# Two-layer transformer block on one core: layer 1's first expert weights, routing rows and last stores moved into the softmax stage, sigmoid tiles in a new order

**Profiler page.** How to read it: one execution, slowest core, us unless ns; L and a number is a source line. 1 busy time by engine, 2 the same in 40 slices (tenths; PEclk the granted TensorE clock), 3 DMA queues, 4 the chain that set the end, 5 groups by cost and what they waited for, 6 DMA issues and landing times. The chain is left out here.

```text
span 1255.2 us, 22357 instructions
## 1 busy us (share of the span) xinstructions
PE 1065.5 (85%) x7844; PEld 648.8 (52%) x7844; DVE 739.5 (59%) x1644; ACT 747.6 (60%) x1121; POOL 551.5 (44%) x744
## 2 busy tenths in 40 slices
PE   2499999569999664999999999999999248999997
PEld 2333333247777452455455545545555136778785
DVE  6123221057877625678878787777773035776766
ACT  1378888355555312677777777777776145555553
POOL 1146565366555312133444344333223258656564
PEclk9999999779999855799999899999999679999999
DMA  5511110353365329688888788888770174434343
GB/s 148 201 51 43 41 45 20 99 158 116 116 181 183 111 95 303 196 248 241 241 238 239 221 248 228 248 232 254 222 217 8 51 219 144 112 116 123 116 122 94
DMA packets 148348, 197.42 MB, mean 157 GB/s; under 512 B 34553, under 2 KB 115546, under 8 KB 148186
## 3 DMA queue, kind: packets, MB, share of 16 engines
q1 hardware_dynamic: 127084, 184.98, 47.3%
q0 software_dynamic: 21152, 11.01, 5.2%
HBM read 123.00 MB, written 72.74 MB: 156 GB/s over the span
## 5 line engine op out<-in xcount | busy, mean ns | idle before, releaser
L873 ACT ACTIVATE a_probs<-a_duo 128x1024 f32<-128x1024 f32 x256 | 261.7, 1025 | 83.0 <-PE a_duo L806 82.1
L1277 POOL TENSOR_TENSOR f_hid_lo<-f_hid,f_hid_hi 128x512 fp32r<-128x512 f32 (+1 forms) x168 | 216.7, 1292 | 142.1 <-ACT f_hid_hi L1249 142.1
L720 POOL DMA_DIRECT2D scr_y1c<-a_y x256 | 126.7, 504 | 260.2 <-DVE a_y L900 247.9
L924 DVE TENSOR_REDUCE a_part<-a_duo 128x2 f32<-128x1024 f32 (+3 forms) x256 | 215.7, 855 | 16.2 <-PE a_duo L781 14.6
L917 DVE CUSTOM_DVE_ANT_0 a_band_sum<-a_duo,a_rel_raw 128x256 f32<-128x256 f32 (+2 forms) x320 | 131.4, 448 | 91.7 <-PE a_duo L781 64.7
L532 ACT ACTIVATE a_probs<-a_duo 128x1024 f32<-128x1024 f32 x192 | 147.8, 814 | 34.5 <-PE a_duo L490 32.9
L869 ACT ACTIVATE a_rel<-a_rel_ps 128x384 f32<-128x384 f32 x246 | 120.4, 489 | 58.5 <-PE a_rel_ps L768 45.0
L821 PE MATMUL a_acc_ps<-a_probs,a_v 128*32 128x256 f32 x2048 | 148.2, 397 | 0.1
L768 PE MATMUL a_rel_ps<-emb_all,a_q 24*128 24x384 f32 x247 | 114.6, 464 | 25.6 <-ACT a_rel L869 10.3
L1403 DVE TENSOR_TENSOR f_hid<-f_u,f_share 128x512 f32<-128x512 f32 (+1 forms) x168 | 116.3, 692 | 29.1 <-POOL f_hid_lo L1277 7.4
L479 POOL TENSOR_TENSOR a_probs<-a_probs,const 128x256 f32<-128x256 f32 x128 | 95.3, 765 | 85.2 <-ACT a_probs L532 85.1
(11 more groups left out here) (210 smaller groups left out, 1945.4 us busy)
## 6 DMA issues: line engine op xcount, KB each, us to landing
scr_rel<-a_rel SPq DMA_DIRECT2D x128, 384.0 KB, 3.6
a_rel_raw<-scr_rel SPq DMA_DIRECT2D x128, 384.0 KB, 4.4
f_share<-scr_cw SPq DMA_DIRECT2D x144, 128.0 KB, 3.0
f_share<-scr_cw SPq DMA_DIRECT2D x44, 256.0 KB, 3.2
f_raw<-in_w SPq DMA_DIRECT2D x33, 192.0 KB, 3.4
scr_y1c<-a_y POOLq DMA_DIRECT2D x256, 8.0 KB, 3.6
f_share<-scr_cw SPq DMA_DIRECT2D x20, 192.0 KB, 2.9
f_share<-scr_cw SPq DMA_DIRECT2D x16, 224.0 KB, 3.0
```

Of the source, the lines that this page charges most:

```text
L720: pool.dma_start(scr["y1c"][w, b, head, :, at:at + QUARTER], ys[32 * (2 * hd + c) + HD * w:32 * (2 * hd + c) + HD * (w + 1), h % 2, :]).th ...
L873: act.activation(probs[:, n % KEPT, :], bank_pair("t", n)[:], ACT.Exp, scale=SCALE).then_inc(exp_done, 1)
L924: ins = dve.tensor_reduce(part[:, h % 2, x, :, j % 4], both[:, :, lo * P:hi * P], AX.X, ALU.max, negate=True)
L1277: pool.tensor_tensor(hid_lo[0:m, n % 4, :], hid[0:m, n % 2, :], f32(hid_hi[0:m, n % 4, :]), ALU.subtract).then_inc(lo_ready, 1)
```

**Old kernel.**

- median of 3 runs: 1256.85 us (1256.82 to 1257.79)
- profiled execution: own time, span: 1257.0 us, 1255.2 us
- TensorE (PE) busy: 1065.5 us, 85%
- ScalarE (ACT) busy: 747.6 us, 60%
- VectorE (DVE) busy: 739.5 us, 59%
- GpSimd (POOL) busy: 551.5 us, 44%
- mean granted TensorE clock: 0.929 of full speed

**Task.**

```python
xn = layernorm(x)                                    # layer 0
Q, K, V = heads(xn) * sign(bv_q), * sign(bv_k), * sign(bv_v)
attn0 = where(causal, sigmoid(Q @ K.T * SCALE * 4), 0) @ V
cw = top-4 routing weights over 32 experts           # tokens x experts
ffn0 = sum_e cw[:, e] * ((silu(xn@w1[e]+b1[e]) * (xn@w3[e]+b3[e])) @ w2[e] + b2[e]) + shared(xn)
x = x + attn0 + ffn0

xn = layernorm(x)                                    # layer 1
q, k, v = heads(xn @ Wq.T), heads(xn @ Wk.T), heads(xn @ Wv.T)
att = softmax((q @ k.T + rel_pos(q, pos_emb_k)) * hd**-0.5)
attn1 = (att @ v) @ Wproj.T
cw = top-4 routing weights over 16 experts, normalised
ffn1 = sum_e cw[:, e] * ((silu(xn@gate[e].T) * (xn@up[e].T)) @ down[e].T) + shared(xn)
out = x + attn1 + ffn1
```

**Patch.**

- Sigmoid attention: the key tiles of a half go in a mixed order (`UPPER`, `LOWER`), values are issued every second slot, for two slots, with a lag of 4.
- Softmax attention: the maxima's row moves from row 24 to row 31 of each group of 32, so contractions go over 31 or 32 rows (the rows between are zero in q). Its probabilities partly lie in `xn` and `yT`.
- Routing weights of layer 1 are turned two token tiles at a time in the transposes of the maxima, from half 23 of 32 on, and stored, and the first four shares loaded, before the stage ends.
- While the softmax stage runs, from the fifth turn of its loop on, POOL loads and splits the weights of layer 1's first 7 chunks, one of the three factors (896 columns) per turn, in an unused part of `cwT`; the expert stage loads the other 18 in six groups.
- The last two sums are stored by SP, and the stores of sums are waited for in the next stage, ahead of the loads that read them. In layer 1 the split of `wproj` moves behind chunk 7.

```diff
-    HELD, LAG = 9, 3
+    HELD, LAG = 9, 4
+    UPPER, LOWER = (0, 7, 1, 6, 2, 5, 3, 4), (0, 3, 1, 2)
...
-            return (pair, 1, i) if i < NB else (pair, 0, i - NB)
+            return (pair, 1, UPPER[i]) if i < NB else (pair, 0, LOWER[i - NB])
...
-                                            start=(kt == 0), stop=(kt == 4 * x + 2 * c + 1))
+                                            start=(kt == 0), stop=(kt == (4 if x else 1 + c)))
...
             valued = 0
             for n in range(SLOTS + LAG):
                 if n < SLOTS:
                     scores(n)
-                if n >= HELD:
+                if n >= HELD and n % 2 == 1:
                     while valued <= n - LAG:
                         values(valued)
                         valued += 1
...
-    MROW = K3
+    KEYROWS = 31
+    MROW = KEYROWS
...
+def share_out(weights, scr, sp, share, n):
+
+    ti, c = n // len(weights.layer.chunks), n % len(weights.layer.chunks)
+    for e, a, b in weights.owners(c):
+        row = scr["cw"][e:e + 1, ti * CH:(ti + 1) * CH]
+        sp.dma_start(share[a:b, n % SHARES, :], bass.AP(row.tensor, row.offset, [[0, b - a], [1, CH]])).then_inc(weights.share_loaded[n % SHARES], 16)
+
...
+def weights_loaded(weights, d, eng, stage, step):
+
+    k, slots = weights.layer.index, len(stage)
...
+    yield
+    for i, (m, a, b) in enumerate(weights_pieces(weights, step)):
+        if i >= slots:
+            eng.wait_ge(weights.lo_ready, i - slots + 1)
+        to = stage[i % slots][:, 0:b - a]
+        if m == 2:
+            eng.dma_start(to.rearrange("p (c n) -> p c n", n=D),
+                          d[f"w2_{k}"][a:b].rearrange("(c p) n -> p c n", p=P)).then_inc(weights.loaded[i % slots], 16)
+        else:
+            eng.dma_start(to, d[f"w{2 * m + 1}_{k}"][:, a:b]).then_inc(weights.loaded[i % slots], 16)
+        yield
+
+
+def weights_split(weights, eng, stage, step):
+
+    slots = len(stage)
+    for i, (m, a, b) in enumerate(weights_pieces(weights, step)):
+        eng.wait_ge(weights.loaded[i % slots], 16 * (i // slots + 1))
+        eng.tensor_copy(weights.hi[m][:, a:b], stage[i % slots][:, 0:b - a]).then_inc(weights.hi_ready, 1)
+        yield
+        eng.wait_ge(weights.hi_ready, i + 1)
+        eng.tensor_tensor(weights.lo[m][:, a:b], stage[i % slots][:, 0:b - a], f32(weights.hi[m][:, a:b]),
+                          ALU.subtract).then_inc(weights.lo_ready, 1)
+        yield
...
-        probs = tile("probs", [P, KEPT, T])
+        more = tile("probs", [P, KEPT - 4, T])
+        probs = [flat(sb["xn"])[:, 0:T], flat(sb["xn"])[:, T:2 * T], sb["yT"][:, 0:T], sb["yT"][:, T:2 * T]] + [more[:, i, :] for i in range(KEPT - 4)]
...
+        def y_store(eng, h, done):
+            pair, x = h // 2, h % 2
+            eng.wait_ge(y_saved, h + 1)
+            for hd in range(2):
+                for c in range(2):
+                    b, head = pair // (H // 2), 2 * pair % H + hd
+                    at = x * HALF + c * QUARTER
+                    for w in range(2):
+                        eng.dma_start(scr["y1c"][w, b, head, :, at:at + QUARTER],
+                                      ys[32 * (2 * hd + c) + HD * w:32 * (2 * hd + c) + HD * (w + 1), h % 2, :]).then_inc(done, 16)
...
-                                     f32(rows_sb[4 * hd:4 * hd + 4, h % 2, :])).then_inc(row_stored[h % 2], 16)
-            weights_stored(router, sb, scr, sp)
-            for s in range(2):
-                sp.wait_ge(y_stored[s], 16 * 8 * PAIRS)
+                                     f32(rows_sb[64 + 4 * hd:68 + 4 * hd, h % 2, :])).then_inc(row_stored[h % 2], 16)
+            sp.wait_ge(router.cw_saved, NB)
+            for i in range(2):
+                sp.dma_start(scr["cw"][0:L1.E + 1, :].rearrange("e (t i p) -> i e t p", i=2, p=P)[i],
+                             sb["cwT"][(L1.E + 1) * i:(L1.E + 1) * (i + 1), 0:NB * P].rearrange("e (t p) -> e t p", p=P)).then_inc(router.cw_stored, 16)
+            y_store(sp, 2 * PAIRS - 2, y_stored[2])
+            sp.wait_ge(router.cw_stored, 32)
+            for n in range(SHARES):
+                share_out(weights, scr, sp, weights.share, n)
+            y_store(sp, 2 * PAIRS - 1, y_stored[2])
...
+            loading, splitting = weights_loaded(weights, d, pool, stage, STEP), weights_split(weights, pool, stage, STEP)
             for pair in range(4, PAIRS + 4):
                 done = 16 * (pair - 4)
-                store(2 * (pair - 4))
+                if pair < PAIRS + 3:
...
-                store(2 * (pair - 4) + 1)
+                if pair < PAIRS + 3:
+                    y_store(pool, 2 * (pair - 4) + 1, y_stored[1])
...
-            for s in range(2):
-                pool.wait_ge(y_stored[s], 16 * 8 * PAIRS)
+                if pair >= 8:
+                    for _ in range(2 if pair == 8 else 1):
+                        next(loading, None)
+                    for _ in range(2):
+                        next(splitting, None)
...
+                to = rows(pair, hd, KEYROWS)
                 pe.matmul(rel_bank(r)[:, 0:BAND], qs[to, home(pair), j * P:(j + 1) * P], emb_all[to, :],
                           start=True, stop=True).then_inc(rel_ready, 1)
...
+                    wait(pe, router.cw_saved, min((m - 3) // 8 + 1 - TURN, NB))
...
-                    pe.transpose(max_rows, negmax[:, h % 2, :, :].rearrange("p a b -> p (a b)"), ident).then_inc(row_ready, 1)
+                    pe.transpose(joint_rows, joint[:, h % 2, :], ident).then_inc(row_ready, 1)
...
-            weights_turned(router, sb, pe, banks)
...
-            weights_saved(router, sb, act, banks)
...
+            dve.memset(f32(qs[:]), 0.0).then_inc(ones_ready, 1)
             dve.memset(f32(kb[:]), 1.0).then_inc(ones_ready, 1)
...
+                        if 0 <= h - TURN < NB:
+                            if h == TURN:
+                                dve.wait_ge(router.cw_ready, 1)
+                            then(dve.tensor_copy(joint[:, h % 2, 0:2 * (L1.E + 1)].rearrange("p (t e) -> p t e", t=2),
+                                                 router.cw[:, 2 * (h - TURN):2 * (h - TURN) + 2, :]))
+                        dve.tensor_reduce(joint[:, h % 2, 64:72],
                                           part[:, h % 2, :, :, :].rearrange("p k a b -> p (a b) k"), AX.X, ALU.min).then_inc(max_ready, 1)
                 if (m - 2) % 8 == 7 and 0 <= m - 2 < SLOTS:
                     h = (m - 2) // 8
                     dve.wait_ge(row_ready, h + 1)
                     if h >= 2:
                         dve.wait_ge(row_stored[h % 2], 32 * (h // 2))
-                    dve.tensor_copy(rows_sb[:, h % 2, :], max_rows).then_inc(row_saved, 1)
+                    dve.tensor_copy(rows_sb[64:72, h % 2, :], max_rows).then_inc(row_saved, 1)
+                    if 0 <= h - TURN < NB:
+                        at = (h - TURN) * P
+                        dve.tensor_copy(sb["cwT"][0:2 * (L1.E + 1), at:at + P], shown).then_inc(router.cw_saved, 1)
                 if n >= 32 and n % 16 in (0, 5, 7, 12):
                     next(choosing, None)
             for _ in choosing:
...
-        starts = [0, 1, *range(3, K, GRP), K]
+        starts = [*range(EARLY, K, GRP), K] if EARLY else [0, 1, *range(3, K, GRP), K]
...
+        split_at = {(1 + GRP * g if EARLY else starts[g - 2]): g for g in range(0 if EARLY else 2, len(groups))}
+        load_at = {(1 + GRP * (g - 1) if EARLY else starts[g - 2]): g for g in range(2, len(groups))}
+        if EARLY < K:
+            raw = tile("raw", [P, 2, 3, GRP * P])
+            wide = (K - EARLY) * P
...
-            def share_out(n):
-                ti, c = n // K, n % K
-                wait(sp, hid_ready, n - WB + 1)
-                for e, a, b in owners(c):
-                    row = scr["cw"][e:e + 1, ti * CH:(ti + 1) * CH]
-                    sp.dma_start(share[a:b, n % WB, :], bass.AP(row.tensor, row.offset, [[0, b - a], [1, CH]])).then_inc(share_loaded[n % WB], 16)
-
-            load(0)
-            load(1)
-            for n in range(WB):
-                share_out(n)
+            if k == 0 and not EARLY:
+                next(weights_loaded(weights, d, sp, [raw], P))
+            for g in range(min(2, len(groups))):
+                load(g)
+            if not weights.shared:
+                for n in range(WB):
+                    share_out(weights, scr, sp, share, n)
+            if k == 1:
+                sp.dma_start(wp[:], d["wproj"]).then_inc(small, 16)
+            for s, n in enumerate(y_counts):
+                sp.wait_ge(y_stored[s], n)
             if k == 0:
                 sp.dma_start(yv[:].rearrange("p (b t) -> p b t", b=B), scr["y0"]).then_inc(att_loaded, 16)
                 sp.dma_start(wqkv[:], d["wqkv"]).then_inc(next_loaded, 16)
...
                 for w, t_ in enumerate((yv, ysum)):
                     sp.dma_start(flat(t_).rearrange("p (b t) -> p b t", b=B), scr["y1r"][w]).then_inc(att_loaded, 16)
             for n in range(M + TAIL):
```

(117 more changed lines are left out.)

90 lines of the change are left out of this document (32 added, 58 removed).

**After the run.** Run time went down by 4.3%.

| | before | after |
|---|---|---|
| median of 4 runs | 1257.32 us (1256.82 to 1259.44) | 1203.45 us (1202.99 to 1204.56) |
| ratio | | 0.957, 95% interval 0.9553 to 0.9586 |
| span of the profiled execution | 1255.2 us | 1202.7 us |

The account below looks back on a forecast made before the run. TensorE was taken to pace all stages (1065.5 of 1255.2 us busy), the change acting where it idles or alternates. Boundary 27 plus sigmoid stage 10 minus softmax losses 1 gave 36 us saved: 1221 us, range 1205 to 1234.

Parts of the forecast that it names:

- the sigmoid stage's term: Sigmoid attention: values issued for two slots and long and short tiles mixed would save 10 us of 168.
- the halving: Sigmoid stage: ScalarE, busy 141.3 of 168 us, caps the 20 us saving, so only half, 10 us, was taken.
- The undivided 20 us: Sigmoid stage: paired value matmuls save 0.21 us for two slots, 20 us for 96, before ScalarE's cap.
- the strongest danger: Sigmoid stage grows 20 us as values wait for POOL's masks, sums' loads eat expert gain: 1262 us; slower 0.04.
- The boundary: Change from softmax stage to layer 1's experts: 32 us gained, 5 us given back, net 27 us.
- The 32 us: Softmax stage to layer 1's experts: the third expert chunk starts at about 986 instead of 1018.58, 32 us earlier.
- The 5 us to be given back: Layer 1's experts: shares of the fifth chunk still queue behind the attention sums, costing 5 us.
- The losses: Softmax body: extra clears, copies and wider rows cost an estimated 1 us.

Follow-up runs that it names:

- a control on the same chip: The changed kernel itself, nothing altered, run on the same chip as the run with routing weights turned at the end and shares loaded late; 1199.98 us, ratio 0.9565.

**Why the prediction was wrong: right in direction, the sigmoid stage's term too small by half.**

**The main cause.** The kernel went from 1257.32 to 1203.45 us through two gains that hardly touch each other. 23.1 us come from the sigmoid stage (177.0 to 153.9 us), practically all of it from issuing the value matmuls of two slots together, with the longer lag that goes with it: with values issued singly and the lag of 3 put back, the stage took 176.5 us and the kernel 1223.31. 34.3 us come from the stretch between the last softmax values and the end (279.9 to 245.6 us), where the next stage used to wait for stores, routing weights and expert weights. Some 5 us are lost again: 2.2 at the start of the softmax stage, which every execution after the change repeats, and 3 elsewhere, which lie within what differs from one execution to another.

**The sigmoid stage, forecast 10 us, measured 23.** This is the step that failed, and in it the halving. The prediction worked out 0.21 us for each two slots, from 0.64 us for one slot's value matmuls alone and 1.07 for two, so 20 us for 96; then it took only half, because ScalarE, busy 141.3 of 168 us, was said to cap the stage. The busy times it went by showed no such cap: they left ScalarE 26.7 us idle, more than the 20. Nor was the busy time a floor here. The same 192 sigmoids took ScalarE 147.8 us when more of them came singly and 139.7 when more ran on behind each other (in the softmax stage before the change two exponentials of 128 x 1024 took as little as 1.94 us in a row, and one alone 1.02), and ScalarE's waits for scores fell from 32.9 to 17.1 us. The undivided 20 us would have been near: TensorE's busy time in the value matmuls fell from 115.0 to 97.2 us. The prediction left out the scores, which are now made for two slots together as well; their busy time fell from 86.3 to 67.3 us, in part overlapping that of the values. No run took scores and values apart, nor the twos from the longer lag.

**The mixed order of key tiles** was counted on to feed ScalarE evenly, and as the strongest danger as well, by values that wait for POOL's masks. It did neither. With the plain order put back the stage took 154.7 us (153.9 to 154.9 in five executions with the mixed one) and the kernel 1202.25. What the traces show beside the gain is that TensorE changes half as often between scores (contractions over 24 rows) and values (outputs 32 columns wide): the idle time of its weight loader ahead of score matmuls fell from 87.5 to 57.6 us, and went back to 87.3 with single values. The Trainium skill, page "TensorEngine Tiling (Array Packing)", section "Key Properties", says that changing the tiling mode, and not just the tile, drains TensorE. The trace agrees as far as it can: a wait, most often of 0.41 us, stands ahead of the score loads that follow values, once for each slot before and once for two after. That a drain is what fills this wait no row shows.

**The boundary, forecast 32 us less 5, measured 33.6 to the third chunk and 34.3 to the end.** The 32 us were right: the prediction kept 10 us between the last values and the third expert chunk, and 9.7 were measured. The 5 us to be given back, for shares queued behind the attention sums, are the second term that missed. VectorE did wait for such shares (1.87 us for one, 9.7 us for eight in the first 50 us), but from the third chunk to the end it took 235.9 us against 236.6 before. With one part put back at a time, the stretch from the last values to the end grew from 245.6 us (245.2 to 245.9 in four executions that leave it as changed) to 255.4 (last two sums stored by POOL), 258.2 (no weights loaded early) and 259.0 (routing weights turned at the end, shares loaded late). That is 9.8, 12.6 and 13.4 us, 35.8 together against 34.3 gained: no single part is the boundary's cause, each carries about a third. The kernel's median rose by 7, 8.4 and 10 us in these runs, the last against a control on the same chip. The later wait for the stores and the later split of `wproj` were not put back alone; the sum leaves little room for them.

**What the prediction had inside that sum was partly wrong.** It listed the landing of the last sums' stores among the waits. With only these stores put back on POOL's queue, they landed 1.6 us after their issue, and the next stage started 8 us after the last of them had landed, with no DMA moving. The program's wait for them stood in the next stage there, and still the gap after the last values was 14.6 us instead of 4.6. So it isn't a wait written in the program for these stores; what the stage's end does in these 8 us the traces don't show, and it stays open. With SP storing these sums and the routing weights turned and stored at the end, the next stage began some 1 us after the last bytes had moved.

**The losses, forecast 1 us.** The start of the softmax stage grew from 2.1 to 4.3 us; the six other executions after the change show 4.2 to 4.5. A clear of the query tile (1.76 us on VectorE) now comes ahead of the first loads, which are issued 4.4 us after the stage's first instruction instead of 2.3; no run took it out. The softmax stage itself took 506.7 us before and 502.4 to 508.2 after. Whether the score matmuls contract over 24 or 25 rows or over 31 or 32 makes no difference that shows: their weight loads take 186 to 190 ns in both, and the granted clock of the stage is 0.94 in both.

**What to carry to other kernels.**

Where two kinds of small matmuls alternate on TensorE, try issuing them in batches: here two slots at a time gave 23 us of 177, and no reordering of the work was needed. Before you halve a gain because another engine would cap it, compare the gain with that engine's idle time (here 26.7 us against 20), and don't take its busy time as a floor when it waits ahead of its instructions. At the boundary of two stages list all that the next one waits for, and move all of it: here three parts had to go, and each one put back lengthened the boundary by 10 to 13 us and the kernel by 7 to 10.

**What the runs showed of the hardware that wasn't expected.**

Eight small stores on POOL's queue as the last work of a stage kept all engines from the next stage for 10 us longer than the same stores on SP's (14.6 against 4.6 us after the last values; 4.5 to 4.7 in three more executions with SP's), though POOL's stores had landed 1.6 us after their issue and some 8 us before the next stage began. The Trainium skill, page "DMA: Bandwidth & Descriptors", section "Issuing engine by pattern", gives simple loads and stores to Sync's queue and calls that path generally faster. The trace agrees for the end of the stage; for single stores it can't be compared, as the trace gives no landing times for SP's stores of the sums.
